# Two small additions ahead of each gather, and the two similarity products on separate row halves, in a one-core language-model tower

## What was changed

Each of the 32 gathers of a window gets two one-column additions ahead of it in place of one for each four gathers; both wait for the signal of the addition before. The normalised sequence is written twice, side by side, so that one transpose gives two copies of `xnT` on partitions 0 to 63 and 64 to 127; the weights of the second side lie on partitions 64 to 127. Both similarity products are issued in slot 34, one to the bank `XA` and one to `GO`, which the gathered products share, and ScalarE copies them in slots 35 and 36. The two one-column matmuls (`fence`) ahead of the 64-column transposes are left out, and the transposes are now 128 columns wide.

```diff
-        order_p = sb("order_p", [P, GROUPS + 1], F32)
+        order_p = sb("order_p", [P, 2 * GATHERS + 1], F32)
-        pk_m = sb("pk_m", [C, 2 * HEADS * KEYS], F32)
+        pk_m = sb("pk_m", [P, HEADS * KEYS], F32)
...
-                    wait(pool, S["order_ok"], GROUPS * (t - 1) + q + 1)
                     if first == 0:
                         wait(pool, S["gmm"], PICKED * (t - 1) + h + 1)
-                    g.tensor_tensor(order_p[:, q:q + 1], order_p[:, GROUPS:], order_p[:, GROUPS:], ALU.add).then_inc(
-                        S["order_ok"], 1)
                     for n in range(first, first + LUMP):
                         at = h * TILES + n
+                        for k in range(2):
+                            wait(pool, S["order_ok"], 2 * (GATHERS * t + at) + k)
+                            g.tensor_tensor(order_p[:, 2 * at + k:2 * at + k + 1], order_p[:, 2 * GATHERS:],
+                                            order_p[:, 2 * GATHERS:], ALU.add).then_inc(S["order_ok"], 1)
                         g.indirect_dma_start(picks[:, h, n, :], None, pick_d[h],
                                              bass.IndirectOffsetOnAxis(gidx[:, par, at:at + 1], 0)).then_inc(
                             S[f"pick{h}_in{n // LUMP}"], 16)
...
                         pe.wait_ge(S["gweight_ok"], b + 1)
                         wait(pe, S["gkv_ok"], b)
+                        if F:
+                            pe.wait_ge(S["sim_ok"], 2 * b + 4)
...
                 if s == 17:
                     pe.wait_ge(S["rwkv_ok"], b + 1)
-                    fence(XA[:, 320:321])
-                    tr(XA[0:C, 320:448], rwkv[:, :], id_f[:, :]).then_inc(S["rw_tr"], 1)
+                    tr(XA[:, 320:448], rwkv[:, :], id_f[:, :]).then_inc(S["rw_tr"], 1)
...
                 if s == 32:
                     pe.wait_ge(S["xn_ok"], b + 1)
-                    fence(XA[:, 0:1])
-                    tr(XA[0:C, 0:P], xn[:, :], id_f[:, :]).then_inc(S["xn_tr"], 1)
+                    tr(XA[:, 0:P], xn[:, :, :].rearrange("p a c -> p (a c)"), id_f[:, :]).then_inc(S["xn_tr"], 1)
                 if s == 34:
                     pe.wait_ge(S["xnT_ok"], b + 1)
-                    mm(XA[:, :], xnT[:, :], pk_m[:, 0:512], start=True, stop=True).then_inc(S["sim_mm"], 1)
-                if s == 36:
-                    pe.wait_ge(S["sim_ok"], 2 * b + 1)
-                    mm(XA[:, :], xnT[:, :], pk_m[:, 512:1024], start=True, stop=True).then_inc(S["sim_mm"], 1)
+                    wait(pe, S["gkv_ok"], b - 1)
+                    wait(pe, S["gweight_ok"], b)
+                    for side, bank in enumerate((XA, GO)):
+                        lo = side * C
+                        mm(bank[:, :], xnT[lo:lo + C, :], pk_m[lo:lo + C, :], start=True, stop=True).then_inc(
+                            S["sim_mm"], 1)
...
                         if F:
-                            pe.wait_ge(S["sim_ok"], 2 * t + 4)
+                            pe.wait_ge(S["sim_ok"], 2 * t + 3)
...
-                    a(xnT[:, :], XA[0:C, 0:P], ACT.Copy).then_inc(S["xnT_ok"], 1)
-                for side, at in ((0, 35), (1, 37)):
-                    if s == at:
+                    a(xnT[:, :], XA[:, 0:P], ACT.Copy).then_inc(S["xnT_ok"], 1)
+                for side, bank in enumerate((XA, GO)):
+                    if s == 35 + side:
                         act.wait_ge(S["sim_mm"], 2 * b + side + 1)
                         wait(act, S["shifted_ok"], 2 * b)
-                        a(sim[:, side], XA[:, :].rearrange("p (h k) -> p h k", h=HEADS), ACT.Copy).then_inc(S["sim_ok"], 1)
+                        a(sim[:, side], bank[:, :].rearrange("p (h k) -> p h k", h=HEADS), ACT.Copy).then_inc(S["sim_ok"], 1)
...
-                    v.tensor_scalar(xn[:, :], h1[:, :], mv[:, 0:1], rstd[:, :], ALU.subtract, ALU.mult).then_inc(
+                    v.tensor_scalar(xn[:, :, :], h1[:, None, :].to_broadcast([P, 2, C]), mv[:, 0:1], rstd[:, :], ALU.subtract, ALU.mult).then_inc(
                         S["xn_ok"], 1)
```

More of the change, by code:

```diff
@@ L227, in tower @@
         rden = sb("rden", [P, C], F32)
-        rwkv = sb("rwkv", [P, C], F32)
+        rwkv = sb("rwkv", [P, P], F32)
         rwT = sb("rwT", [C, T], F32)
         h1 = sb("h1", [P, C], F32)
-        xn = sb("xn", [P, C], F32)
-        xnT = sb("xnT", [C, T], F32)
+        xn = sb("xn", [P, 2, C], F32)
+        xnT = sb("xnT", [P, T], F32)
         sim = sb("sim", [P, 2, HEADS, KEYS], F32)
@@ L335, in _ @@
             sp.dma_start(tw_d[0:1, :], time_w[None, TIME_LEN - T:]).then_inc(S["tw_w"], 16)
-            sp.wait_ge(S["consts"], 17)
+            sp.wait_ge(S["consts"], 18)
             sp.dma_start(tw_d[1:2, :], junk[0:1, 0:T]).then_inc(S["tw_w"], 16)
@@ L448, in window @@
                     sp.wait_ge(S["xnT_ok"], b + 1)
-                    sp.dma_start(xn_d[bass.ds(b, 1)].rearrange("a c t -> (a c) t"), xnT[:, :]).then_inc(S["xn_w"], 16)
+                    sp.dma_start(xn_d[bass.ds(b, 1)].rearrange("a c t -> (a c) t"), xnT[0:C, :]).then_inc(S["xn_w"], 16)
                 if Tl:
@@ L506, in _ @@
             g.memset(xxT[:, :], 0.0).then_inc(cs, 1)
+            g.memset(rwkv[:, :], 0.0).then_inc(cs, 1)
             for n, m in enumerate((eT2[C:C + 1, :, :], meanT[C:C + 1])):
-                pool.wait_ge(cs, 11 + n)
+                pool.wait_ge(cs, 12 + n)
                 g.memset(m, 1.0).then_inc(cs, 1)
-            pool.wait_ge(cs, 13)
+            pool.wait_ge(cs, 14)
             g.iota(key_code[:, :, :], [[CODE, KEYS], [0, TOPK]], base=0, channel_multiplier=0,
@@ L519, in _ @@
                    allow_small_or_imprecise_dtypes=True).then_inc(cs, 1)
-            pool.wait_ge(cs, 17)
+            pool.wait_ge(cs, 18)
             for m, base, step, op, fill in ((id_f[:, :], 0, -1, ALU.not_equal, 1.0),
@@ L530, in _ @@
                             fill=MASKED, base=0, channel_multiplier=1).then_inc(cs, 1)
-            n = 22
+            n = 23
             for m, s0, s1 in ((sel_s, (0, CI, 2 * CI), (SIDE0_ROWS, SIDE0_ROWS + CJ, SIDE0_ROWS + 2 * CJ)),
@@ L603, in fence @@
                 mm(column, id_b[:, :], id_b[:, 0:1], start=True, stop=True)
-            pe.wait_ge(S["consts"], 38)
+            pe.wait_ge(S["consts"], 39)
             pe.wait_ge(S["loads_w"], 48)
@@ L616, in _ @@
                 k, r = n // 4, (n % 4) * D_KEY
-                last = mm(PD[n // HEADS][0:C, (n % HEADS) * KEYS:(n % HEADS + 1) * KEYS],
+                lo = n // HEADS * C
+                last = mm(PD[n // HEADS][lo:lo + C, (n % HEADS) * KEYS:(n % HEADS + 1) * KEYS],
                           pkqT[r:r + D_KEY, k, :], keysT[r:r + D_KEY, k, :], start=True, stop=True)
@@ L731, in chunk_sum, with gathered @@
                     S["pv_done"], 1)
-            def gathered(s, t, b, par):
+            def gathered(s, t, b, par, F=False):
                 for n in range(GATHERS):
@@ L863, in window @@
                         tail(s, t, F)
-                        gathered(s, t, t, par)
+                        gathered(s, t, t, par, F)
                     if Cc:
@@ L883, in _ @@
                 act.wait_ge(S["pk_step"], HEADS * (n + 1))
-                a(pk_m[:, n * 512:(n + 1) * 512], PD[n][0:C, :], ACT.Copy).then_inc(S["pk_ok"], 1)
+                a(pk_m[n * C:(n + 1) * C, :], PD[n][n * C:(n + 1) * C, :], ACT.Copy).then_inc(S["pk_ok"], 1)
             act.wait_ge(S["toep_tr"], 1)
@@ L1118, in _ @@
             v.tensor_copy(sp_u[:, :, :, :], sp_f[:, :, :, :]).then_inc(S["span_ok"], 1)
-            dve.wait_ge(S["consts"], 38)
+            dve.wait_ge(S["consts"], 39)
             grid = id_f[:, :].rearrange("p (n a) -> p n a", n=TILES)
@@ L1255, in front @@
                     dve.wait_ge(S["den_step"], 2 * b + 2)
-                    v.tensor_tensor(rwkv[:, :], rden[:, :], XA[:, 256:320], ALU.mult).then_inc(S["rwkv_ok"], 1)
+                    v.tensor_tensor(rwkv[:, 0:C], rden[:, :], XA[:, 256:320], ALU.mult).then_inc(S["rwkv_ok"], 1)
                 if s == 22:
```

## The program it belongs to

```python
q = (x @ Wq_pk).reshape(b, n, P, HEADS, DIM_KEY).transpose(2, 0, 1, 3, 4)
sim = jnp.einsum('pbnhd,pkhd->pbnhk', q, pk_keys)          # 2 sides, 8 heads, 64 keys
scores, idx = jax.lax.top_k(sim, PK_TOPK)                  # 16 of 64 on each side
...
final_scores, pk_idx = jax.lax.top_k(score, FINAL_TOPK)    # 16 of the pairs
final_scores = jax.nn.softmax(final_scores, axis=-1)
...
k = jnp.einsum('bnhk,bnhkd->bnhd', kv_scores, keys_table[ind])
v = jnp.einsum('bnhk,bnhkd->bnhd', kv_scores, values_table[ind])
```

## Baseline

| | before |
|---|---|
| time, median of three runs | 14663.58 us |
| time of the profiled execution | 14616.14 us |
| its span | 14614.4 us |
| TensorE matmul busy | 11785.1 us (81%) |
| VectorE busy | 10646.0 us (73%) |
| ScalarE busy | 5923.7 us (41%) |
| GpSimd busy | 4834.5 us (33%) |
| granted TensorE clock, mean | 0.907 of full |
| chain that ended last | PE 44%, DVE 26%, another core or an unknown queue 14%, issue 11% |

### Profiler output for the unedited kernel

The page is one execution under the profiler, slowest core; times in us unless marked ns, Lnnn a source line. Parts: engine busy times, 40 slices in busy tenths (PEclk is TensorE's granted clock), DMA queues, the critical chain, the costliest instruction groups (busy, mean ns, idle before and its releaser), DMA issues.

```text
span 14614.4 us, 218898 instructions
## 1 busy us (share of the span) xinstructions
PE 11785.1 (81%) x48235; PEld 6439.3 (44%) x48235; DVE 10646.0 (73%) x45616; ACT 5923.7 (41%) x13725; POOL 4834.5 (33%) x5410
## 2 busy tenths in 40 slices
PE   5378788887888888878878888787888887888887
PEld 5234444444444444444444444444444444444444
DVE  2578777777777777777777777777777777777763
ACT  1134444444444444444444444444444444444444
POOL 5433323333233233332333333323323333233220
PEclk9999898898999889899989889899899998998997
DMA  4133333333434334334333333343333433433342
GB/s 105 29 101 101 95 95 96 97 98 93 102 93 101 93 94 101 98 88 105 95 97 97 95 99 97 92 102 93 98 96 93 101 98 90 105 95 95 96 105 52
DMA packets 1401199, 1379.41 MB, mean 94 GB/s; under 512 B 680979, under 2 KB 1256952, under 8 KB 1351160
## 3 DMA queue, kind: packets, MB, share of 16 engines
q1 hardware_dynamic: 1259512, 1089.41, 30.1%
q0 software_dynamic: 141056, 284.50, 7.4%
HBM read 1188.68 MB, written 202.13 MB: 95 GB/s over the span
## 4 chain that ended last, share of the span: by engine, by line
PE 44%; DVE 26%; another core or an unknown queue 14%; issue 11%; ACT 3%; DVEq 1%; DMA 0%; SPq 0%; POOL 0%; ACTq 0%; POOLq 0%
PE ps_o L730 20%; PE ps L719 7%; DVE W L1174 5%; PE ps L713 5%; DVE hot_s L1444 2%; PE ps_g L744 2%; PE ps_c L829 2%; PE ps_c L841 2%; PE ps_c L822 1%; DVE pair_hot L1396 1%; ACT E L930 1%; DVE hot_s L1453 1%; PE ps_c L810 1%; DVE cand L1216 1%
## 5 line engine op out<-in xcount | busy, mean ns | idle before, releaser
L1174 DVE SCALAR_TENSOR_TENSOR W<-ps,E 128x512 f32<-128x512 f32 x6144 | 4187.7, 682 | 3335.6 <-remote 1752.8
L930 ACT ACTIVATE E<-ps 128x512 f32<-128x512 f32 x6144 | 3557.9, 593 | 3288.7 <-PE ps L713 2305.9
L591 POOL DMA_INDIRECT scratch_s<-pick_d,gidx x4096 | 4278.2, 1044 | 1158.9 <-issue 1060.2
L730 PE MATMUL ps_o<-W,table_s 128*128 128x512 f32 x8192 | 4334.4, 614 | 0.0
L719 PE MATMUL ps<-scratch_s,sel_d 128*128 128x512 bf16 x6144 | 2437.3, 397 | 1004.4 <-issue 456.9
L587 POOL TENSOR_TENSOR order_p<-order_p 128x1 f32<-128x1 f32 x1024 | 291.5, 285 | 7954.8 <-DVE gidx L1477 7924.4
L713 PE MATMUL ps<-scratch_s,sel_s 128*128 128x512 bf16 x6144 | 2426.6, 395 | 2.3 <-DMA scratch_s<-rows_d 2.3
L730 PE MATMUL ps_o<-W,scratch_s 128*128 128x512 f32 x4096 | 2214.6, 627 | 63.8 <-ACT kv_out L935 56.0
L744 PEld LDWEIGHTS ps_g<-gweight,scratch_s 128*128 128x128 f32 x8192 | 1464.6, 205 | 1334.8 <-issue 1290.2
L730 PEld LDWEIGHTS ps_o<-W,table_s 128*128 128x128 f32 x8192 | 1615.1, 197 | 677.1 <-issue 105.0
L719 PEld LDWEIGHTS ps<-scratch_s,sel_d 128*128 128x128 bf16 x6144 | 774.0, 126 | 2379.8 <-issue 1301.4
(11 more groups left out here) (247 smaller groups left out, 13838.2 us busy)
## 6 DMA issues: line engine op xcount, KB each, us to landing
scratch_s<-rows_d SPq DMA_DIRECT2D x3072, 128.0 KB, 5.1
table_s<-tab_d SPq DMA_DIRECT2D x256, 1024.0 KB
scratch_s<-tab_d SPq DMA_DIRECT2D x128, 1024.0 KB, 5.4
rows_d<-rowsT_s SPq DMA_DIRECT2D x128, 768.0 KB
scratch_s<-pick_d,gidx POOLq DMA_INDIRECT x4096
kv_c<-kv_d SPq DMA_DIRECT2D x128, 512.0 KB, 6.5
kv_d<-kv_out SPq DMA_DIRECT2D x192, 256.0 KB
kv_d<-kv_g SPq DMA_DIRECT2D x128, 128.0 KB, 1.9
```

Of the source, the lines that this page charges most:

```text
L591: g.indirect_dma_start(picks[:, h, n, :], None, pick_d[h], bass.IndirectOffsetOnAxis(gidx[:, par, at:at + 1], 0)).then_inc(S[f"pick{h}_in{ ...
L730: mm(PO[:, :], table_of(j), W[:, j % WD, :], start=c == 0, stop=c == CHUNKS - 1).then_inc(S["pv_done"], 1)
L930: a(E[:, j % ED, :], PS[j % PSN][:, :], ACT.Exp).then_inc(S["exp_ready"], 1)
L1174: v.scalar_tensor_tensor(W[:, j % WD, :], PD[j % PDN][:, :], float(TOPK), E[:, j % ED, :], op0=ALU.is_lt, op1=ALU.mult).then_inc(S["weight ...
```

## A guess before measuring

TensorE was taken to set the pace of the dense chunks. Saving 1.2 us and losing 0.3 us a window gave 0.9 us, over some 125 windows 113 us: 14550 us, with 14420 to 14860 holding it 8 times in 10.

## On the chip

Change in run time: -16.9%.

The changed kernel takes 12173.71 us, the median of eight runs (12141.67 to 12205.77), beside 14658.38 us for the kernel before (also the median of eight); the ratio is 0.8305, with a 95% interval of 0.8293 to 0.8317. The profiled execution took 12172.56 us.

The account below looks back on a forecast made before the run.

Parts of the forecast that it names:

- The sum behind 14550 us: Per window: 1.2 us saved on the similarity side less 0.3 us lost on VectorE, 0.9 us over some 125 windows.
- The additions make the train of 32 gathers 14 us longer: GpSimd's gathers in a window: 0.45 us more on each, so the train ends near 7446 instead of 7432.
- Some 23 us remain: Slack from the longer train's end near 7446 to TensorE's last quarter at 7469.0; the additions themselves would cost nothing.
- VectorE may lose 0.3 us a window: Allowance for VectorE's work where the added GpSimd additions meet it: 0.3 us a window lost.
- The second similarity product and the idle time before it: TensorE: 1.44 us product plus 1.5 us idle weight load, at most 2.9 us a window; 1.1 us counted as saved.
- the fences: Two one-column matmuls ahead of the transposes; leaving them out was to save about 0.1 us a window.
- The strongest way to the other side: Remote wait up to 16.36 us lasts as long as gathers: 2.6 us a window lost, about 14990 us; slower overall 0.32.
- The odds of 0.54 for a faster kernel: Chance given to the changed kernel being faster, beside 0.14 for the same and 0.32 for slower.

## Afterwards

### Why the prediction was wrong

The main cause of the outcome is the pause that the additions put between the gathers. In the kernel before, GpSimd issued 32 gathers a window with 0.31 us between them (the median), and while it did so, signals of TensorE arrived late, by 15.7 us in the stop that was followed through; all engines that wait for TensorE stood, and TensorE's granted clock fell to the lower level. Two additions ahead of each gather widen the pause to 0.63 us, and nearly all signals come in time. With the additions alone the kernel took 12205.3 us against 14980.9 us beside it. With the rest of the change alone, here the similarity side (both similarity products issued together, the wider transposes, the left-out fences), it took 15003.7 us against the same. The prediction had this link between gathers and waits only as a risk, and with the sign turned round.

**TensorE is busy four fifths of the time and sets the pace, and the sum is over what the change adds and takes out.** True of the stretches in which TensorE works. But the page of the kernel before gave 14% of the chain, 2046 us, to "another core or an unknown queue" in a program of one core. The sum behind 14550 us took this standing as fixed and gave the additions no effect on it. That is the step that failed: in the changed kernel 1924 us of it are gone, and with the additions alone it has 1% of the chain as well.

**The additions make the train of 32 gathers 14 us longer.** Right: it grew from 44.2 us (7386.99 to 7431.23) to 58.2 us.

**Some 23 us remain between the end of the train and the last quarter of TensorE's gathered products, so the additions cost nothing.** The slack was right for windows of 107.25 us. At 87.30 us it is used up: TensorE's gathered products now stand 154.4 us in all for gathers that haven't landed (36.5 us before), and GpSimd has 6% of the chain. The conclusion that additions off the critical path leave the time alone was wrong: what GpSimd does between two gathers set when TensorE's signals got through.

**VectorE may lose 0.3 us a window where the additions meet it.** Not seen: its mask on the chunks takes 680 ns after and 682 ns before, and it is busy 10593.6 us after and 10646.0 us before.

**The second similarity product and the idle time before it take up to 2.9 us of a window, of which the change gives back 1.1 us; the fences give 0.1 us.** Mis-sized, and in part misread. The 1.50 us for which TensorE's weight load was idle ahead of this product were put down to ScalarE's copy of the first. That copy ended at 7405.62 us, and TensorE's matmuls ran on without a gap, two for a value product from 7406.40 to 7408.31 us and the similarity product from 7408.24 us, so there was no such wait to save. With this side alone the ratio was 1.0004 (0.9987 to 1.0021), so at most 0.13% less, or 0.15 us of a window of 15003.7 / 128 = 117 us, where 1.2 us was forecast. Both products do stand side by side now (13.5 us each in 1000 us of the changed kernel). With the additions as before, VectorE's waits for late signals were 1528.4 us in 8000 us, where the kernel before had 1047.7 us on another chip, so what the products gave may have gone there; that is not shown. What they give once the standing is gone isn't resolved: 12205.3 us without them and 12173.7 us with them come from different chips. The lines of the kernel before on that copy and on TensorE ahead of the second product are these:

```profile
7405.02 0.60 ACT L978 ACTIVATE sim<-ps_a 128x512 f32<-128x512 f32 x1 [3.76 <-PE ps_a L776]
...
7406.40 1.91 PE L730 MATMUL ps_o<-W,table_s 128*128 128x512 f32 x2
...
7408.24 1.67 PE L779 MATMUL ps_a<-pk_m,xnT 64*128 64x512 f32 x2
```

**The strongest way to the other side: the remote wait lasts as long as the gathers.** The prediction looked at the right wait, 16.36 us of ScalarE that ended at 7433.81 us, and got the direction wrong. The wait did end just after the last gather (7431.23 us). It does not hang on how long the train is but on how little pause is in it: with a mean pause between gathers of 0.35, 0.48, 0.64 and 0.81 us (one addition for four gathers, one for each, two for each, and two of which each waits) the chain had 14, 16, 8 and 1% of it; eight waiting additions ahead of each four gathers, 0.97 us on the mean, left 2%. A train longer by 14 us has fewer late signals than the short one: 645 of 18845 recorded ones against 2760 of 20695. The odds of 0.54 for a faster kernel rested on the similarity side, so that it did come out faster is luck.

The gain adds up from the two pages, with shares rounded to whole per cents: 1924 us less of "another core or an unknown queue", and 710 us less of TensorE on the chain (6430 to 5720 us). Its busy time fell alike, from 11785.1 to 11043.7 us for nearly the same matmuls, while its mean granted clock went from 0.907 to 0.992. VectorE and ScalarE have some 950 us less on the chain, and GpSimd and DMA some 1100 us more, for the gathers that are on it now. The span fell by 2444 us.

What stays open is the path by which GpSimd's gathers hold TensorE's signals. Shown are: it is TensorE's signals that are late, hardly any of VectorE's or ScalarE's, and only around the trains of gathers; a pause lets them through, ahead of each gather or of each fourth (eight additions ahead of four gathers gave 12470.5 us against 14622.8); half the bytes for each gather change next to nothing (14614.2 us against 14576.0), but the number of transfers and GpSimd's work for each stayed the same there. Also open is what the waits between the additions do beside the time they take, as both kernels with nearly the whole gain have them. Not tried: three or more additions without a wait, fewer and larger transfers at the same rate, a pause that is no addition, and fewer signals on TensorE's side.

### What to carry to other kernels

In a program of one core, a chain share of "another core or an unknown queue" is time to be explained, not a constant: look up which signal the waiting instruction needed, and whether its producer was long done. Where the producer is TensorE and GpSimd is issuing indirect gathers back to back, put some 0.3 us more between them, if the gathers have slack; here two additions did it, each waiting for the one before. A change to an engine off the critical path is then priced by what it does to others' signals, beside its own time.

### What the runs showed that was not expected

TensorE's signals can arrive 15.7 us after its work (7418.05 to 7433.79 in the kernel before) while GpSimd issues a gather every 1.27 us, and four of them then come within 0.14 us. At a gather every 1.60 us the waits for them all but vanish: VectorE's remote waits in 8000 us went from 1047.7 to 32.7 us in the changed kernel.

```profile
DVE W L1179 <- remote: 32.7, 23, 2.6
```

The effect is steep: with one addition ahead of each gather (median pause 0.38 us) the ratio to the kernel before was 0.9949, with two that don't wait (0.51 us) it was 0.9205, with two that wait (0.63 us) 0.8148. The Trainium skill, page "SBUF — State Buffer", section "Who interferes with whom", says of the memory's ports that "PE and ACT never wait on anyone". No run here has a number on the ports; but the engines that need TensorE's signals, ScalarE among them, did stand while GpSimd issued gathers, ScalarE for 16.36 us up to 7433.81 us in the kernel before. The Trainium skill, page "VectorE: DVE Perf Modes", section "The TRN2 errata — SBUF-src ops pay a fixed extra latency per instruction", advises to space dense semaphore increments that come from several engines. Spacing is what helped here, though it was the gathers that were spaced, and no run here shows that the two are the same thing.
